# Second attention: shifts and output rows transposed through DRAM instead of on TensorE

## The diff under test

The kernel keeps the output of the attention in its transposed form. The shift is negated in the maximum's own instruction, split by POOL (by DVE for the first two quarters), turned in 32x32 blocks by DVE, stored to DRAM and fetched as rows. The output of a quarter goes to DRAM; two quarters at a time the head rows and the sums are fetched back (sums as 128x32), the reciprocals are stored and fetched spread over 16 rows each, and POOL scales. No PE transpose is left for shifts, outputs or the rows of the projection. The order within a quarter is changed: the values product of a key tile stands between the second and the third maximum of the next query tile. Batches are projected in their natural order, all four tiles of batch 0 within the attention block; the high and low parts of batches 0 and 1 are made there by DVE, those of 2 and 3 in the head by ACT and POOL. Rows are placed as `attn_rows` beside their low parts in `attn`.

```diff
     def read_maximum(self, nc, g, q, h, bank):
-        return nc.vector.reduce_max(self.top[g % 2][:, q, h:h + 1], bank[:], AXIS_X)
+        return nc.vector.tensor_reduce(self.top[g % 2][:, q, h:h + 1], bank[:], AXIS_X, ALU.max, negate=True)
-    def make_shift(self, nc, g):
...
-    def turn_shift(self, nc, g, bank, ident):
...
+    def turn_shift(self, nc, g):
+
+        return nc.vector.transpose(self.shiftT[g % 2][:], fp32(self.shift[g % 2][:].rearrange("p h a q -> p (h a q)")))
+
+    def store_shift(self, sp, g):
+
+        sp.dma_start(self.shift_dram[g].rearrange("j (q b i) -> b (j q) i", q=TPB, b=P // 32),
+                     self.shiftT[g % 2][:]).then_inc(self.shift_out[g % 2], DMA)
     def send_shift(self, sp, g, s):
...
+        sp.wait_ge(self.shift_out[g % 2], DMA * (g // 2 + 1))
+        source = self.shift_dram[g].rearrange("(k i a) n -> i a k n", k=2, i=2)
+        for half in range(2):
+            row = 64 * half + 3 * HD
+            sp.dma_start(fp32(self.qS[s][row:row + 2, :, :]), source[half]).then_inc(self.shift_in[s], DMA)
...
             for g in range(GROUPS):
                 if g < TILES:
                     nc.gpsimd.tensor_tensor(x[:, g, :], x[:, g, :], bout[:], ALU.add)
                 elif g < TILES + DK:
                     split_weight(g - TILES)
-                normalise(g)
+                if g >= 4 and g % 2 == 0:
+                    scale((g - 4) // 2)
+                if g + AHEAD < GROUPS:
+                    split_shift(g + AHEAD)
+            scale(PAIRS - 2)
+            scale(PAIRS - 1)
...
-                    wait_count(sp, out_ready, g)
+                    wait_count(sp, scores_ready, 2 * KT * g)
...
                     early.load(sp, scr, g + RING - 1, (g + RING - 1) % RING)
+                if g >= 4 and g % 2 == 0:
+                    fetch_rinv((g - 4) // 2)
                 if g + 1 < GROUPS:
-                    shifts(g + 1, (g + 1) % RING)
+                    sp.wait_ge(shift_turned, g + 1)
+                    early.store_shift(sp, g + 1)
+                if g:
+                    store_out(g - 1)
+                if g + 1 < GROUPS:
+                    early.send_shift(sp, g + 1, (g + 1) % RING)
+                if g >= 2 and g % 2 == 0:
+                    fetch_pair((g - 2) // 2)
+                if g >= 3 and g % 2:
+                    store_rinv((g - 3) // 2)
+            store_out(GROUPS - 1)
+            fetch_rinv(PAIRS - 2)
+            fetch_pair(PAIRS - 1)
+            store_rinv(PAIRS - 1)
+            fetch_rinv(PAIRS - 1)
...
             for g in range(GROUPS):
-                scores(g, 0, 0)
...
+                for k in range(KT):
+                    scores(g, k, 0)
+                    maxima(g + AHEAD, k, 0, 1)
+                    if k:
+                        values(g, k - 1)
+                    elif g:
+                        values(g - 1, KT - 1)
+                    maxima(g + AHEAD, k, 2)
+                    scores(g, k, 1)
+                    maxima(g + AHEAD, k, 3)
             values(GROUPS - 1, KT - 1)
-            out_product(0, range(0, DK // 2))
-            turn_out(GROUPS - 1)
-            out_product(0, range(DK // 2, DK)).then_inc(wout.y_ready, 1)
-            out_product(1, range(DK)).then_inc(wout.y_ready, 1)
+            pe.wait_ge(wout.rows_split, DK)
+            pe.wait_ge(wout.split_done, DK)
+            for t in range(TPB):
+                out_product(t)
...
-                exponentials(g, 1, 0)
-                if g + 1 < GROUPS:
-                    copy_shifts(g + 1)
-                exponentials(g, 1, 1)
-                if g:
-                    copy_sums(g - 1)
-                for k in (2, 3):
+                for k in range(1, KT):
                     exponentials(g, k, 0)
                     exponentials(g, k, 1)
...
+            def turn_shift(g):
+
+                wait_count(dve, shift_parts, 2 * (g + 1 - AHEAD))
+                wait_count(dve, early.shift_out[g % 2], DMA * (g // 2))
+                early.turn_shift(nc, g).then_inc(shift_turned, 1)
...
             for g in range(GROUPS):
...
+                    if g + AHEAD < GROUPS:
+                        if q == 0:
+                            wait_count(dve, shift_parts, 2 * (g + 1 - AHEAD))
+                        read_maxima(g + AHEAD, q)
+                    if q == 0 and g + 1 < GROUPS:
+                        turn_shift(g + 1)
+                    if q == 1 and g >= 3 and g % 2:
+                        reciprocals((g - 3) // 2)
+                if g >= GROUPS - ROWS_BATCHES:
+                    split_rows(g - GROUPS + ROWS_BATCHES)
...
-            for t in range(ROWS_AHEAD, TPB):
-                out_product(0, t)
-                turn_rows(1, t - ROWS_AHEAD)
             pe.wait_ge(const_in, (3 + DK) * DMA)
...
+            lo_rows(ROWS_BATCHES)
             for j in range(B + 2):
+                if j == B - 2:
+                    lo_rows(B - 1)
                 if j < B:
                     normalise(j)
```

More of the change, by code:

```diff
@@ L1333, in __init__ @@
         self.ctxT = self.slots[:, 2]
-        self.rows = self.slots[:, 0:2].rearrange("p s i k n -> p (s i k n)").rearrange(
-            "p (t h k c) -> p t h k c", t=TPB, h=2, k=DK)
+        self.rows_hi = [self.slots[:, s].rearrange("p i k n -> p (i k) n") for s in range(ROWS_BATCHES)]
         self.top = [sb(f"top{i}", [P, TPB, GROUP], FP32) for i in range(2)]
-        self.shift = [sb(f"shift{i}", [P, TPB, GROUP, 2], FP32R) for i in range(2)]
-        self.shiftT = [sb(f"shiftT{i}", [2 * GROUP, S], FP32R) for i in range(2)]
+        self.shift = [sb(f"shift{i}", [P, GROUP, 2, TPB], FP32R) for i in range(2)]
+        self.shiftT = [sb(f"shiftT{i}", [P, 2 * GROUP * TPB], FP32) for i in range(2)]
+        self.shift_dram = nc.dram_tensor("shift_rows", [GROUPS, 2 * GROUP, S], FP32, kind="Internal").ap()
+        self.shift_out = [ctx.enter_context(nc.semaphore(f"early_shift_out{i}")) for i in range(2)]
         self.shift_in = [ctx.enter_context(nc.semaphore(f"early_shift_in{s}")) for s in range(4)]
@@ L1354, in read_maximum, with shift_parts @@
     def read_maximum(self, nc, g, q, h, bank):
-        return nc.vector.reduce_max(self.top[g % 2][:, q, h:h + 1], bank[:], AXIS_X)
-    def make_shift(self, nc, g):
[L1358 to L1362, removed]
+        return nc.vector.tensor_reduce(self.top[g % 2][:, q, h:h + 1], bank[:], AXIS_X, ALU.max, negate=True)
+    def shift_parts(self, g):
+        parts = self.shift[g % 2][:].rearrange("p h a q -> p q h a")
+        return [parts[:, :, :, a] for a in (HI, LO)]
     def maximum(self, nc, g, s, q, h, bank):
@@ L1425, in phase_qkv1 @@
         ctxT = early.ctxT
-        xn = fp32(attn[:, TILES - TPB:TILES, :])
+        xn = wout.rows[:, TILES - TPB:TILES, :]
         xnT = sb("xnT", [P, 2, DK, S], FP32R)
@@ L1889, in phase_rope_attention1 @@
         probs = [sb(f"probs{k}", [P, GROUP, S]) for k in range(KT)]
-        outT = sb("outT", [P, S])
-        sums = [sb(f"sums{i}", [P, KT * GROUP, VCOLS]) for i in range(2)]
-        rinv = [sb(f"rinv{i}", [P, KT * GROUP]) for i in range(2)]
+        outT = [sb(f"outT{i}", [P, S]) for i in range(2)]
+        sums = [sb(f"sums{i}", [P, PAD]) for i in range(2)]
+        rinv = [sb(f"rinv{i}", [P, PAD]) for i in range(2)]
+        rinv_rows = [sb(f"rinv_rows{i}", [P, S]) for i in range(2)]
         bout = sb("bout", [P, D])
@@ L1945, in _, with store_out, fetch_pair, store_rinv @@
                     split_weight(g - TILES)
-                normalise(g)
+                if g >= 4 and g % 2 == 0:
[4 more added lines that the diff above has]
+            scale(PAIRS - 1)
         @block.sync
         def _(sp):
-            def shifts(g, s):
-                sp.wait_ge(shift_copied, g)
-                early.send_shift(sp, g, s)
+            def store_out(g):
+                sp.wait_ge(out_copied, g + 1)
+                sp.dma_start(out_dram[g], outT[g % 2][:]).then_inc(out_stored[g % 2], DMA)
+            def fetch_pair(i):
+                for half in range(2):
+                    sp.wait_ge(out_stored[half], DMA * (i + 1))
+                wait_count(sp, rinv_made, i - 1)
+                wait_count(sp, out_done, i - 1)
+                sp.dma_start(sums[i % 2][:], heads_of(i)[:, HD, :].rearrange("h (c n) -> h c n", n=PAD)).then_inc(sums_in[i % 2], DMA)
+                sp.dma_start(raw_rows(i), heads_of(i)[:, 0:HD, :]).then_inc(rows_in[i % 2], DMA)
+            def store_rinv(i):
+                sp.wait_ge(rinv_made, i + 1)
+                sp.dma_start(rinv_dram[i], rinv[i % 2][:]).then_inc(rinv_stored[i % 2], DMA)
+            def fetch_rinv(i):
+                sp.wait_ge(rinv_stored[i % 2], DMA * (i // 2 + 1))
+                wait_count(sp, out_done, i - 1)
+                sp.dma_start(rinv_rows[i % 2][:], rinv_dram[i].rearrange("(h c) n -> h (c n)", c=HD).unsqueeze(1)
+                             .to_broadcast([2 * GROUP, HD, S])).then_inc(rinv_in[i % 2], DMA)
```

(96 more changed lines are left out.)

244 lines of the change are left out of this document (71 added, 173 removed).

## The computation

```python
q = rope((LN(x) @ Wq).reshape(b, n, 32, 16)); k = rope(...)   # b=4, n=512, 32 heads of 16
logits = einsum('bqhd,bkhd->bhqk', q, k) / sqrt(16)
attn = einsum('bhqk,bkhd->bqhd', softmax(logits), v).reshape(b, n, 512)
x = x + attn @ Wout + bout
# then: x = x + expert feed-forward(LN(x)), with a router, masks and LoRA products
```

## Baseline

| | before |
|---|---|
| time, median of 3 (lowest to highest) | 1694.01 us (1693.64 to 1695.86) |
| span of the profiled execution | 1694.2 us |
| PE busy | 1590.1 us (94%) |
| DVE busy | 1068.1 us (63%) |
| ACT busy | 771.8 us (46%) |
| POOL busy | 457.5 us (27%) |
| exponentials of the attention, first to last start | 646.6 to 991.7 us |
| stretch 800 to 900 us: PE, DVE, ACT, POOL busy | 99.89, 95.90, 81.86, 15.42 us |
| the same stretch: granted PE clock, DMA share, GB/s | 1.00, 0.31, 75 |

### Its profile

The page is one execution under the profiler, slowest core; times in us unless marked ns, Lnnn a source line. Parts: engine busy times, 40 slices in busy tenths (PEclk is TensorE's granted clock), DMA queues, the critical chain, the costliest instruction groups (busy, mean ns, idle before and its releaser), DMA issues. The chain is left out here.

```text
span 1694.2 us, 25176 instructions
## 1 busy us (share of the span) xinstructions
PE 1590.1 (94%) x8560; PEld 1184.2 (70%) x8560; DVE 1068.1 (63%) x1965; ACT 771.8 (46%) x1236; POOL 457.5 (27%) x422
## 2 busy tenths in 40 slices
PE   6987789999967979999999999999999999999998
PEld 5776689999956754444444457678888888888886
DVE  5887733222228979999999946645555557454546
ACT  4653323333225436888888854443333332323232
POOL 1120023323216862111210012242233233333332
PEclk8998789999988998999999999999999999999999
DMA  8995326654245765233322212452333345422221
GB/s 276 341 353 199 108 82 228 242 198 159 82 167 175 250 182 135 77 77 77 75 67 74 55 21 112 143 173 85 128 93 123 128 179 204 161 94 69 72 69 50
DMA packets 110363, 236.39 MB, mean 140 GB/s; under 512 B 39888, under 2 KB 53840, under 8 KB 101536
## 3 DMA queue, kind: packets, MB, share of 16 engines
q1 hardware_dynamic: 104000, 214.33, 38.0%
q0 software_dynamic: 6240, 20.45, 3.6%
HBM read 274.84 MB, written 93.45 MB: 217 GB/s over the span
## 5 line engine op out<-in xcount | busy, mean ns | idle before, releaser
L1355 DVE TENSOR_REDUCE early_top<-r_ring 128x1 f32<-128x512 f32 x480 | 297.6, 684 | 8.5 <-PE r_ring L1366 7.0
L2119 ACT ACTIVATE r_probs<-r_st 128x1024 f32<-128x1024 f32 x256 | 249.9, 1022 | 60.6 <-PE r_st L1990 60.5
L48 PE MATMUL f_bank<-late_xnT,late_weights 128*128 128x512 f32 x1056 | 252.5, 392 | 0.0
L48 PEld LDWEIGHTS f_bank<-late_xnT,late_weights 128*128 128x128 f32 x1056 | 196.7, 188 | 41.1 <-issue 0.7
L2932 DVE TENSOR_TENSOR attn<-attn,f_bank 128x512 f32<-128x512 f32 x132 | 90.8, 688 | 194.1 <-PE f_bank L48 130.7
L48 PE MATMUL m_bank<-w_place,m_xT 128*128 x936 | 168.4, 329 | 3.0 <-DVE m_xT L1247 3.0
L2926 ACT ACTIVATE attn<-f_bank 128x512 f32<-128x512 f32 x132 | 78.9, 598 | 179.2 <-PE f_bank L56 124.7
L48 PEld LDWEIGHTS m_bank<-w_place,m_xT 128*128 128x128 f32 x936 | 153.6, 190 | 6.8 <-issue 3.6
L3137 POOL TENSOR_TENSOR wout_split<-attn,wout_split 128x512 fp32r<-128x512 f32 x66 | 85.5, 1297 | 187.0 <-ACT wout_split L3113 187.0
L2019 PE MATMUL r_out<-r_probs,early_v 128*17 128x512 f32 x1024 | 134.7, 598 | 0.8 <-ACT r_probs L2119 0.8
L56 PE MATMUL f_bank<-late_am,late_weights 128*128 128x512 f32 x528 | 134.4, 390 | 0.3 <-DVE attn L2932 0.3
(11 more groups left out here) (346 smaller groups left out, 2818.2 us busy)
## 6 DMA issues: line engine op xcount, KB each, us to landing
w_place<-expert_split SPq DMA_DIRECT2D x72, 1408.0 KB
w_place<-expert_split SPq DMA_DIRECT2D x36, 1024.0 KB
late_w_dram<-late_weights SPq DMA_DIRECT2D x11, 1920.0 KB, 7.5
expert_split<-w_place SPq DMA_DIRECT2D x10, 1408.0 KB, 8.9
w_place<-expert_split SPq DMA_DIRECT2D x36, 384.0 KB
late_weights<-late_w_dram SPq DMA_DIRECT2D x11, 1024.0 KB, 5.0
late_weights<-late_w_dram SPq DMA_DIRECT2D x11, 896.0 KB, 4.7
early_slots<-y_rows SPq DMA_DIRECT2D x16, 512.0 KB, 7.1
```

The lines of the kernel that those rows point to most:

```text
L48: last = nc.tensor.matmul(out, l, r, start=(i == 0), stop=(i == len(passes) - 1))
L1355: return nc.vector.reduce_max(self.top[g % 2][:, q, h:h + 1], bank[:], AXIS_X)
L2119: nc.scalar.activation(probs[k][:, 2 * pair:2 * pair + 2, :], score_bank(k, pair)[:], ACT.Exp, scale=SCALE).then_inc(exp_done, 1)
```

## A guess before measuring

The prediction took DVE to bound the attention quarters. Its terms, -18 - 2 + 7 + 1 - 5 + 2 = -15 us, gave 1679 us, range 1665 to 1694.

## On the chip

Change in run time: +2.5%.

| | before | changed |
|---|---|---|
| time, median (lowest to highest) | 1694.92 us (1693.64 to 1695.86) | 1739.53 us (1737.34 to 1742.84) |
| ratio to before, 95% interval | | 1.0252 [1.0233, 1.0271] |
| span of the profiled execution | 1694.2 us | 1741.1 us |

What follows compares the result with a forecast made beforehand.

Steps and rivals of the forecast that it cites:

- Estimate: 10.3 us instead of 10.9, over 30 quarters -18 us: Second attention, the 30 quarters with maxima: each takes 10.3 us instead of 10.9, -18 us in all.
- The DVE saving: Attention quarters: DVE keeps the maxima, adds a 0.2 us turn and half a reciprocal; 10.3 us instead of 10.9.
- The last two quarters: End of the attention, quarters without maxima: they follow ACT, which loses two copies each, -2 us.
- The seam to the next block: Behind the attention: PE idles some 7 us for constants, +7; last pair's DRAM trip about as long as four products, +1.
- The head: Behind the constants: some 40 row transposes go, -5 us; GpSimd splits two batches ahead of a normalisation, +2 us.
- The way to the slower side that the prediction named: Attention: shifts crossing DRAM twice land 1 us late per quarter, PE stalls, kernel about 1705 us; slower given 0.19.

## Review

### Why the prediction was wrong

**The main cause.** The change did two things at once: it took the PE transposes away, and it issued the attention's matmuls in another order. The order made the kernel slower. In each key tile the product with the values, which waits for the exponential just made, was issued ahead of the scores from which ACT makes its next exponential. PE works in order, so ACT, product and scores ran one after the other, 2.84 us a tile, where DVE had 2.48 us of work. A second loop stood right behind the first: scores and product together stood between two writes to the three banks that DVE reads the maxima from, 2.92 us a tile, so that with the scores alone put ahead of the product the kernel still took 1723.0 us. With nothing but the order within the tile changed again (scores ahead of the product, and the product directly behind a maximum) the changed kernel took 1691.8 us instead of 1739.5 us. With the product put ahead of the scores in the kernel before, in the three of four tiles where it stood behind them, that kernel took 1764.0 us instead of 1695.9 us. The trips through DRAM that the change adds all stayed in the first of these, and none is in the second.

**The step that failed: "Estimate: 10.3 us instead of 10.9, over 30 quarters -18 us".** It counted DVE's work and took for granted that DVE would stay the bound, with no waiting for PE. That is only so while PE delivers in time. The quarter took 11.93 us: +33 us over thirty quarters instead of -18. Busy time could not show it; the order in the diff could. The diff puts the values product between the second and the third maximum and ahead of the scores of pair 1, and the profile of the kernel before said that DVE stood idle 2.2 us in 100 only, 1.8 of them for PE, which is a property of the old order, not of the amount of work: with the new order put into that kernel it was 16.5 us for PE. One step through a tile on paper, with 1.02 us for the exponential, 1.05 us for the product and 0.5 us for scores as the trace of the kernel before had them, gives 2.57 us a tile at least, and with ACT's copy of 0.6 us 10.9 us a quarter: no gain where -18 us were forecast, so with the rest of the sum some 1697 us. The prediction's text doesn't mention the order.

**The DVE saving was also too large.** Where the order no longer hides it (the kernel of 1691.8 us), the quarter takes 10.76 us, 0.13 less than in the kernel before, not 0.6. The work was forecast nearly right: sixteen maxima 10.01 us (in the kernel before 9.89), the turn 0.20 us and half a 128x32 reciprocal 0.17 us make 10.4 us, for the 10.3 forecast. But it set this sum of durations, without any wait, against the whole length of the old quarter. The like sum of the kernel before is 98.1 of 100 us, 10.7 us a quarter, and since operations overlap in part DVE's busy time is less: 10.44 us (95.90 of 100, 10.89 us a quarter), now 10.13 us (94.18 of 100, 10.76 us). Either way the work fell by 0.3 us, not by 0.6. And DVE waits 0.5 us a quarter for PE, where it waited 0.2 (12.5 us in 260 us, before 5.3), and the forecast put this at nothing. Over all thirty quarters even the 0.13 us did not come out: 327.8 us from the first to the last maximum, in the kernel before 326.1. Here the granted clock was 0.50 from 644 to 657 us, there 1.00.

**The last two quarters: said -2 us, measured +6.9.** ACT does lose its two copies, but these quarters run in the first of the two loops, 2.60 us a tile, and in the last of them the granted PE clock fell to half, which made it 3.75 us a tile. With both loops opened (the kernel of 1691.8 us) the same stretch took 16.3 us, 5.2 less than in the kernel before: there the step has the forecast sign, and more than its size.

**The seam to the next block: said +8 us, measured +6.0.** The seam is where the attention block ends and the constants of the next are loaded. This step held. The last pair's way (output stored 1033.20, sums fetched, reciprocals stored 1040.63 and fetched 1042.05, scaled until 1046.87) ends the block at about 1047 us, 2 us behind the last of four products, and only then are the constants loaded; PE stands still for 8.1 us, until 1053.15, where the kernel before waited 0.67 us for them. The chain of the changed kernel at this place (start, length, what):

```profile
1050.70 2.41 DMA f_mask<-in_L_ffn_Bd
1053.15 3.54 PE f_bank L2357 x16
```

Windows of the changed kernel (PE, weight loads, DVE, ACT, POOL busy; granted clock, DMA share, GB/s):

```profile
1004.00:1014.00 10.00, 6.73 (x48) 1.75 (x48) 7.62 (x17) 7.27 (x9) 1.68 (x3) 1.00 0.17 57
1014.00:1024.00 10.00, 7.15 (x34) 1.49 (x32) 1.32 (x3) 6.24 (x7) 0.00 (x0) 0.55 0.09 30
1024.00:1034.00 10.00, 8.19 (x34) 2.37 (x27) 0.00 (x0) 3.56 (x4) 0.00 (x0) 0.50 0.00 0
1034.00:1047.00 13.00, 11.05 (x46) 8.72 (x44) 3.03 (x5) 0.00 (x0) 2.55 (x2) 0.94 0.25 84
1047.00:1053.00 6.00, 0.00 (x0) 0.00 (x0) 2.79 (x5) 2.19 (x4) 4.94 (x4) 0.68 0.73 134
1053.00:1060.00 7.00, 6.85 (x26) 5.72 (x27) 3.20 (x19) 3.40 (x6) 0.30 (x1) 0.54 0.00 0
```

**The head: said -3 us, measured +2.2 from the constants to the end.** The 40 row transposes are gone (at 0.15 us each they are 6 us, and the sum used 5), and nothing was gained. The transposes of the constants took 3.54 us instead of 2.02, at a granted clock of 0.54, behind the idle 8 us; this alone is 1.5 us. The mean granted clock of the 129 us from the constants on was 0.92, where the kernel before had 0.97. The kernel with both loops opened has the same code in this place, and a granted clock of 0.96 there, and its stretch from the constants to the end is 684.0 us, 1.7 less than in the kernel before. So the forecast gain is there in part, and in the changed kernel it went with the clock; what lowered the clock was not tested.

**The way to the slower side that the prediction named did not happen.** It feared shifts that land late after two hops through DRAM. The changed kernel's scores waited 0.8 us in all for them. A hop is not short: with the store issued at 864.17 the fetch that waits for it was issued at 867.80, 3.6 us later. But the store is issued a quarter ahead of its use. The Trainium skill, page "DMA: Bandwidth & Descriptors", section "Rules for kernel authors", advises to issue a transfer early, compute, and wait late, so that its fixed cost overlaps; the trace agrees, with 0.8 us of waiting in 32 quarters. The same kind of trip at the seam had only the four products beside it, and ended 2 us behind them.

### What to carry to other kernels

When a change reorders the instructions of an in-order engine, walk one period on paper before counting busy time: which instruction waits for the newest result, and what that others need next stands behind it. Issue what feeds the next step of another engine first, the product that consumes the newest result after it; and with few banks between producer and consumer, put a long instruction directly behind a write to them. A transpose or copy that is taken off an engine which others make wait is worth little by itself. So make the removal and the reorder two changes, and time each.

### What the runs showed of the hardware

- The granted clock fell while PE worked. In the last quarter of the changed kernel the windows above show 0.55 and 0.50, that is for the most part 1.2 of 2.4 GHz, after ten microseconds in which PE was busy 6.73 us; the values product went from 1.05 to 1.91 us, and four tiles took 1.15 us more each. With the two loops opened PE was busy 14.08 of 16 us in that place and the clock stayed at 1.00. But idle time of PE alone doesn't explain the falls: the changed kernel held 1.00 from 800 to 900 us with PE busy 89.50 of 100 us, and with the order of the kernel before put back it fell to 0.50 for 3.4 us twice in the middle of the attention (797.6 and 886.3 us), the first time behind 13.1 us in which PE was busy 12.34. What makes it fall stays open here. The Trainium skill, page "TensorE: Matmul & The Clock Gate", section "Part 1: The HAM clock gate", says that the clock is halved by default and activity lifts it. The rise behind the last quarter agrees: the projection products ran back to back from 1032.44 us, and the clock went from 0.50 to 0.94 in the window that follows. The two falls under a busy PE do not fit it as plainly.
- Two maxima on different halves of the array's rows ran side by side: with the fourth maximum put ahead of the scores too, the distance from product to exponential stayed 1.75 us (1.76 us without it).
- The view of waits named a real wait of PE (21.8 us for the output copy) whose removal gave 5 us. In a loop each link can look like the cause; only opening it tells.
